# A two-layer graph kernel: edge attributes split tile by tile, batch norm with features on partitions, node slots not cleared

### Which function is being tuned?

```python
# layer 0: row = src, col = dst
filt = silu(edge_attr @ Wf1 + bf1) @ Wf2 + bf2
agg = segment_sum(x[col] * filt, row, N)
h = silu(agg @ Wu1 + bu1) @ Wu2 + bu2
bn = gamma * (h - mean(h, 0)) * rsqrt(var(h, 0) + 1e-5) + beta
x = layernorm(x + (x + bn))
# layer 1
e = relu((x[dst] - x[src]) @ theta_w.T + theta_b + x[src] @ phi_w.T + phi_b)
x = layernorm(x + where(isfinite(m := segment_max(e, dst, N)), m, 0.0))
```

### What does the change do?

The three-way split of the attributes moves into the placing pass: for each tile ScalarE casts, GpSimd subtracts, ScalarE casts again, up to three tiles ahead, into a ring of four buffers `attr_c` whose rows are 128 wide (120 and eight zeros). Batch norm's mean, variance, scale and shift are columns with features on partitions: the sums of squares are first reduced on VectorE, TensorE sums with a one-column right side, and TensorE brings scale and shift back to rows. The six node slots are no longer cleared before their first gather. The first four edge tiles of layer 1 are loaded ahead of the last two node tiles' stores, and the first gather no longer waits for the last stores of `out`. Memsets of the attribute table and the payload cover only what is read.

```diff
-            act.wait_ge(s_attr_in, 48)
-            for j in range(3):
-                for q in range(SPLITS):
-                    wait(act, sort_s[0]["attr_left"], (j - 1) * SPLITS + q + 1 if j else 0)
-                    act.copy(attr_p[:, q * CH:(q + 1) * CH, (0, 3, 5)[j]:(3, 5, 6)[j], :],
...
+                def attr_cast(j):
+                    first, last = ((0, 3), (3, 5), (5, 6))[j]
+
+                    def body(t):
+                        if j == 0:
+                            wait(act, so["attr_bank"], t.n - 3)
+                        else:
+                            act.wait_ge(so["attr_left"], 2 * t.n + j)
+                        to = attr_c[:, t.slot(4), :, first * G:last * G].rearrange("p s (k g) -> p s k g", g=G)
+                        at = attr_s[:, bass.ds(t.n * SUB, SUB), :].rearrange("p s (k g) -> p s k g", k=1)
+                        act.nop(nofuse=True)
+                        act.copy(to, at.to_broadcast([P, SUB, last - first, G])).then_inc(
+                            so["attr_c" if j == 2 else "attr_cast"], 1)
+                    return body
...
-                    pipeline(act, NT, 2, [(2, table_high), (2, lay_out), (1, silu_h1), (0, high_copy), (0, attr_copy),
-                                          (1, last_rows_out)])
+                    pipeline(act, NT, 4, [(3, weights_out), (5, table_high), (5, lay_out), (4, silu_h1), (3, high_copy), (3, attr_copy),
+                                          (4, last_rows_out), (2, attr_cast(2)), (1, attr_cast(1)), (0, attr_cast(0))])
...
-            for j in range(2):
-                for q in range(SPLITS):
-                    pool.wait_ge(sort_s[0]["attr_cast"], j * SPLITS + q + 1)
+            def attr_rest(j):
+                def body(t):
+                    so = sort_s[0]
+                    at = attr_s[:, bass.ds(t.n * SUB, SUB), :]
+                    pool.wait_ge(so["attr_cast"], 2 * t.n + j + 1)
                     pool.nop(nofuse=True)
-                    pool.tensor_tensor(attr_s[:, q * CH:(q + 1) * CH, :], attr_s[:, q * CH:(q + 1) * CH, :],
-                                       attr_p[:, q * CH:(q + 1) * CH, (0, 3)[j], :],
-                                       ALU.subtract).then_inc(sort_s[0]["attr_left"], 1)
+                    pool.tensor_tensor(at, at, attr_c[:, t.slot(4), :, (0, 3)[j] * G:((0, 3)[j] + 1) * G],
+                                       ALU.subtract).then_inc(so["attr_left"], 1)
+                return body
...
-            pipeline(pool, NT, 2, [(0, scatter_payload(0, sort_s[0], sorted0))])
+            pipeline(pool, NT, 4, [(1, attr_rest(1)), (0, attr_rest(0)), (5, scatter_payload(0, sort_s[0], sorted0))])
...
                 def attr_rows(t):
+                    pe.wait_ge(so["attr_c"], t.n + 1)
                     wait(pe, so["attr_t"], t.n)
                     wait(pe, so["filt"], 2 * (t.n - 1))
                     for g in range(SUB):
-                        mm = pe.transpose(attr_bank[0:G * len(PAIRS), g * P:(g + 1) * P],
-                                          attr_p[:, bass.ds(t.n * SUB + g, 1), :, :].rearrange("p a k g -> p (a k g)"),
-                                          ident_b[:, :])
+                        mm = pe.transpose(attr_bank[:, g * P:(g + 1) * P], attr_c[:, t.slot(4), g, :], ident_b[:, :])
...
-                if t.k is None and t.c < SLOTS:
-                    pool.memset(node_d[:, s, :, :], 0.0).then_inc(nd["cleared"], 1)
-                    pool.wait_ge(nd["cleared"], t.c + 1)
...
-            for j, acc in enumerate((acc_d, acc_q)):
-                for g in range(SUB):
-                    mm = pe.matmul(bank[7][:, j * D:(j + 1) * D], ones[:, 0:P], acc[:, g, :],
-                                   start=(g == 0), stop=(g == SUB - 1))
+            def column_sum(to, rows, first, last):
+                for c in range(KC):
+                    for g in range(first, last):
+                        mm = pe.matmul(to[:, c:c + 1], rows(g)[:, c * P:(c + 1) * P], ones[:, 0:1],
+                                       start=(g == first), stop=(g == last - 1))
+                return mm
...
+            bn(dve.tensor_reduce(bn_sum[:, :], acc_q.rearrange("p g d -> p d g"), mybir.AxisListType.X, ALU.add))
...
-            bn(dve.reciprocal(bn_tmp[:, :], bn_tmp[:, :]))
-            bn(dve.tensor_tensor(bn_scale[:, :], bn_tmp[:, :], rows_b[:, 1, :], ALU.mult))
+            bn(dve.reciprocal(left, sd_of))
+            bn(dve.tensor_tensor(scale, left, cols[:, 5, :], ALU.mult))
...
+            def first_edges(t):
+                if t.k is None and t.n == NN - 2:
+                    sp.wait_ge(s_placed1, 1)
+                    for c in range(4):
+                        load_edges(1, l1)(Tile(c))
+
+            pipeline(sp, NN + 1, SLOTS, [(SLOTS - 1, node_stage(store_nodes)), (0, node_stage(load_nodes)),
+                                         (SLOTS - 1, first_edges)])
```

More of the change, by code:

```diff
@@ L106, in build @@
     FAR = 3.0e38
-    BN_STEPS = 16
+    BN_SQUARES, BN_SCALE, BN_PARTS, BN_SHIFT = 1, 8, 15, 16
     NN = N // (P * R)
@@ L160, in build @@
         w_src = sb("w_src", [P, KC, D])
-        cols = sb("cols", [P, 5, KC])
-        rows_b = sb("rows_b", [P, 4, D])
+        cols = sb("cols", [P, 7, KC])
+        rows_b = sb("rows_b", [P, 2, D])
         shift = sb("shift", [P, D])
-        bn_scale = sb("bn_scale", [P, D])
-        bn_shift = sb("bn_shift", [P, D])
+        bn_col = sb("bn_col", [P, 7, KC])
         bn_mean = sb("bn_mean", [P, D])
@@ L169, in build @@
         h0 = bn_tmp
-        bn_sum = sb("bn_sum", [P, 2, D])
+        bn_sum = sb("bn_sum", [P, D])
         key_i = sb("key_i", [P, 2, COLS], I32)
@@ L216, in build @@
         same_row = sb("same_row", [P, 2, TE + 1])
+        attr_c = sb("attr_c", [P, 4, SUB, P], BF16)
         attr_t = sb("attr_t", [P, TE], BF16)
@@ L227, in build @@
         xt2 = h1
-        layer_all = sb("layer_all", [P, max(8 * KC * TE, COLS * 3 * G)])
+        layer_all = sb("layer_all", [P, 8 * KC * TE])
         agg, zt = (layer_all[:, 2 * i * KC * TE:2 * (i + 1) * KC * TE].rearrange("p (s c e) -> p s c e", s=2, c=KC)
@@ L242, in build @@
         has_edge = node_i[:, :, 1, :].bitcast(F32)
-        shift_parts = sb("shift_parts", [P, 3, D], BF16)
-        shift_b = sb("shift_b", [P, 2, D], BF16)
+        shift_parts = sb("shift_parts", [P, KC, 3], BF16)
+        shift_b = sb("shift_b", [3, 2, D], BF16)
         stats = sb("stats", [P, SLOTS, R, 6])
@@ L280, in sort_sems @@
                 "place_found", "place_ready", "pay_ready", "same_digit") + (
-                "attr_cast", "attr_left", "attr_bank", "attr_t", "h1_bank", "h1", "filt_bank", "filt") * (a == 0)} | {
+                "attr_cast", "attr_left", "attr_c", "attr_bank", "attr_t", "h1_bank", "h1", "filt_bank", "filt") * (a == 0)} | {
                     "scattered": [sem(f"scattered{a}_{i}") for i in range(2)]}
@@ L299, in build @@
         s_bn_sd = sem("batch_norm_sd")
-        nd = {k: sem(f"node_{k}") for k in ("index", "cleared", "scaled", "z", "stats", "moments", "spread", "sd",
+        nd = {k: sem(f"node_{k}") for k in ("index", "scaled", "z", "stats", "moments", "spread", "sd",
                                             "inv", "neg", "rows")}
@@ L305, in build @@
         s_pad_row = sem("pad_rows_written")
+        s_out_end = sem("last_node_rows_of_out_stored")
         s_order = sem("order_step")
@@ L355, in _ @@
                 sp.dma_start(tile[:, :, :], w.rearrange("(c p) d -> p c d", p=P)).then_inc(s_w_in, 16)
-            for j, b in enumerate((bf1, bu1, theta_b, phi_b)):
+            for j, b in ((0, bf1), (1, bu1), (2, theta_b), (3, phi_b), (5, gamma), (6, beta)):
                 sp.dma_start(cols[:, j, :], b.rearrange("(c p) -> p c", p=P),
                              allow_slow_non_contiguous=True).then_inc(s_w_in, 16)
-            for j, b in enumerate((bu2, gamma, beta, bf2)):
+            for j, b in enumerate((bu2, bf2)):
                 sp.dma_start(rows_b[:, j, :],
@@ L413, in store_nodes @@
                     to = node_tiles(table)[t.n] if rows == P else table[NN * P * R:N, :].rearrange("(p r) d -> p r d", r=R)
[L414 to L418, removed]
+                    at_end = table is out and t.k is None and t.n > NN - SLOTS
+                    sp.dma_start(to, norm[0:rows, s, 0:r, :]).then_inc(s_out_end if at_end else nd_out[s], 16)
+            def first_edges(t):
[5 more added lines that the diff above has]
+                                         (SLOTS - 1, first_edges)])
+            pipeline(sp, NT, 4, [(0, lambda t: None if t.k is None and t.n < 4 else load_edges(1, l1)(t))])
         @block.gpsimd
@@ L439, in _ @@
             pool.tensor_copy(ones_b[:, :], ones[:, 0:P])
-            pool.memset(attr_s, 0.0).then_inc(s_const, 1)
+            pool.memset(attr_s[:, REST:COLS, :], 0.0).then_inc(s_const, 1)
             pool.memset(wf1_s[:, :], 0.0).then_inc(s_const, 1)
```

(137 more changed lines are left out.)

4 lines of the change are left out of this document (removed).

### Where does the old version spend its time?

How to read it: one execution, slowest core, us unless ns; L and a number is a source line. 1 busy time by engine, 2 the same in 40 slices (tenths; PEclk the granted TensorE clock), 3 DMA queues, 4 the chain that set the end, 5 groups by cost and what they waited for, 6 DMA issues and landing times.

```text
span 2280.5 us, 34017 instructions
## 1 busy us (share of the span) xinstructions
PE 1867.5 (82%) x8275; PEld 1181.5 (52%) x8275; DVE 1568.4 (69%) x4955; ACT 1062.2 (47%) x2235; POOL 1406.9 (62%) x1422
## 2 busy tenths in 40 slices
PE   4899999969999999687878787738788777877874
PEld 3688888856666666433333333325445444554442
DVE  9977777758999999778888888814444444444443
ACT  4133333313343434267777777734444434444442
POOL 6044444454444544377777777647777777777773
PEclk7999999989999999899999999968888888888887
DMA  3011111136666666279999999942333333333331
GB/s 85 15 68 65 65 65 65 65 119 171 177 189 173 187 174 217 67 260 334 342 341 339 337 342 339 318 114 73 85 89 90 93 97 97 96 98 99 99 99 46
DMA packets 242255, 353.15 MB, mean 155 GB/s; under 512 B 109491, under 2 KB 167599, under 8 KB 242086
## 3 DMA queue, kind: packets, MB, share of 16 engines
q1 hardware_dynamic: 149686, 183.15, 25.5%
q0 software_dynamic: 65856, 141.45, 19.5%
q10 hardware_dynamic: 26672, 28.09, 3.7%
HBM read 210.72 MB, written 180.47 MB: 172 GB/s over the span
## 4 chain that ended last, share of the span: by engine, by line
PE 23%; issue 20%; DVE 19%; POOL 17%; DMA 14%; ACT 5%; DVEq 1%; POOLq 1%; SPq 0%; ACTq 0%
POOL gathered_all L491 6%; PE bank L650 5%; POOL layer_all L528 4%; DMA layer_all<-d_sorted,node_i 4%; DMA gathered_all<-in_x_dram,ends_i 4%; POOL out_dram L500 4%; PE bank L817 3%; PE bank L819 3%; POOL node_x_all L491 3%; DVE layer_all L1249 3%; DMA out_dram<-node_x_all 3%; DMA node_x_all<-x_tab,ends_i 2%; PE bank L798 2%; PE bank L579 2%; PE bank L804 2%
## 5 line engine op out<-in xcount | busy, mean ns | idle before, releaser
L528 POOL DMA_INDIRECT layer_all<-d_sorted,node_i x392 | 391.4, 998 | 125.2 <-issue 109.3
L483 POOL DMA_INDIRECT sorted<-pay_t,place_i x196 | 192.9, 984 | 250.2 <-issue 191.9
L491 POOL DMA_INDIRECT gathered_all<-in_x_dram,ends_i x196 | 207.7, 1060 | 216.0 <-DVE ends_i L1185 161.8
L780 PE MATMUL bank<-layer_all,ident 128*128 128x512 f32 x392 | 198.7, 631 | 101.1 <-DVE layer_all L1325 101.0
L1410 DVE TENSOR_TENSOR_SCAN layer_all<-same_row,layer_all,bank 128x512 f32<-128x512 f32 x96 | 122.9, 1280 | 212.8 <-PE bank L819 212.8
L977 ACT ACTIVATE node_x_all<-bank,neg,inv 128x256 f32<-128x256 f32 x392 | 224.5, 573 | 56.6 <-DVE neg L1356 55.8
L500 POOL DMA_INDIRECT out_dram<-layer_all,tail_i x196 | 195.6, 998 | 79.1 <-issue 57.0
L491 POOL DMA_INDIRECT gathered_all<-x_tab,ends_i x196 | 188.4, 961 | 89.2 <-issue 60.1
L979 ACT ACTIVATE layer_all<-bank,neg,inv 128x256 f32<-128x256 f32 x392 | 225.8, 576 | 0.0
L491 POOL DMA_INDIRECT node_x_all<-x_tab,ends_i x196 | 185.2, 945 | 59.7 <-issue 58.2
L817 PE MATMUL bank<-h_xt,w_dst 128*128 128x512 f32 x392 | 217.1, 637 | 0.0
(11 more groups left out here) (188 smaller groups left out, 3753.0 us busy)
## 6 DMA issues: line engine op xcount, KB each, us to landing
node_x_all<-in_x_dram SPq DMA_DIRECT2D x97, 512.0 KB
x_tab<-layer_all SPq DMA_DIRECT2D x97, 512.0 KB, 3.7
out_dram<-node_x_all SPq DMA_DIRECT2D x97, 512.0 KB, 4.9
edge<-sorted SPq DMA_DIRECT2D x49, 520.0 KB, 4.3
d_sorted<-layer_all ACTq DMA_DIRECT2D x49, 512.0 KB, 3.3
layer_all<-d_sorted,node_i POOLq DMA_INDIRECT x392
sorted<-pay_t,place_i POOLq DMA_INDIRECT x196, 2.4
gathered_all<-in_x_dram,ends_i POOLq DMA_INDIRECT x196
```

What stands on the lines that cost most here:

```text
L483: pool.indirect_dma_start(out=table, out_offset=bass.IndirectOffsetOnAxis(ap=place_i[:, s, g:g + 1].bitcast(U32), axis=0), in_=pay_t[:, s, ...
L491: pool.indirect_dma_start(out=to[:, g, :], out_offset=None, in_=table, in_offset=bass.IndirectOffsetOnAxis(ap=idx[g], axis=0)).then_inc(do ...
L528: pool.indirect_dma_start(out=node_d[0:rows, s, j, :], out_offset=None, in_=d_sorted, in_offset=bass.IndirectOffsetOnAxis(ap=node_i[0:rows ...
L780: pe.matmul(z[i], ident[0:rows, 0:rows], node_d[0:rows, s, 2 * i:2 * i + 2, :].rearrange("p a d -> p (a d)"), start=False, stop=True).then ...
```

### How long did it take before?

| what | value |
|---|---|
| median of 3 runs | 2282.22 us (2279.6 to 2284.67) |
| profiled execution | 2282.21 us, span 2280.5 us |
| counting pass, first and last TensorE matmul (L579) | 12.7 to 88.4 us |
| attribute casts (L869), 128 x 560, 1120, 1680 | 657, 1123, 1589 ns (min, median, max) |
| window 100 to 500 us, mostly placing | PE busy 0.93 of it, VectorE 0.73, ScalarE 0.35, GpSimd 0.48 |
| one tile of placing on TensorE, attribute transposes to attribute transposes (L619) | 263.52 to 271.66 us |
| transposes of a tile: L611 (128 columns wide), L619 (120 wide) | 0.38 us, 0.63 us |
| last square added to the sums (L1231) | 948.74 us, 1.22 us long |
| clearing one node slot (L523), then the wait ahead of its gather | 0.95 us, 0.88 us |
| last node rows issued; first gather of layer 1 (L491) | 1490.09 us; 1497.24 us |

### Did it help?

Change in run time: -0.68%.

The changed kernel takes 2266.07 us (median of 4 runs, 2264.32 to 2266.62), the kernel before 2281.77 us beside it: a ratio of 0.9932, 95% interval 0.992 to 0.9944, or 15.7 us gained. The forecast was 2278 us, 4.5 us gained.

The account below looks back on a forecast made before the run. VectorE paces counting; a ring, as much as TensorE, holds placing; gathers would then set the node stage's start. Counting 15, batch norm 10, early loads 2.5, less placing 23: about 4.5 us gained, so 2278 us, range 2262 to 2295.

Parts of the forecast that it names:

- The loss in placing: Placing, 49 tiles: three casts added to ScalarE's turn, less faster transposes, lose net 0.45 to 0.5 us a tile, some 23 us.
- The casts: Placing: ScalarE's three attribute casts between attr_t and tab_hi take about 0.73 us a tile with their overlap.
- the ring: Placing, 8.1 us a tile: VectorE's pay_t, attribute transposes, ScalarE's attr_t and tab_hi, VectorE again; holds pace as much as TensorE.
- what the ring gives back: Placing: full-width attribute transposes return about 0.25 us a tile (0.63 against 0.38).
- Counting: Before placing: without GpSimd subtracting the whole attribute table beside VectorE, counting ends about 15 us earlier.
- batch norm with its gathers: Before the node stage: VectorE's chain some 11 us shorter, gathers without six clearings run ahead; 10 us gained.
- the early edge loads: Handoff to layer 1: the first gather no longer waits until 1497.24 us; 2 to 3 us gained.
- The way to the other side: Placing: casts, waits and GpSimd against VectorE cost 0.9 us a tile, 44 us in all; kernel 2298 us; slower 0.30.

### Why the direction was right and the size too small

**What made the kernel faster.** The kernel gained 15.7 us. The largest part is counting. Before, GpSimd subtracted the whole attribute table between 28.7 and 51.8 us, and VectorE, which sets the pace of counting, took 3.3 us for a tile instead of 1.15. After, placing begins 18.3 us earlier. With the split of the whole table put back, placing began at 90.5 us again and the kernel took 2270.3 us; with the split put back but GpSimd's subtractions left out, placing began at 74.5 us and the kernel took 2254.1 us, with all of ScalarE's casts still in place. So the subtractions beside VectorE cost 16 us. The Trainium skill ("SBUF — State Buffer", Who interferes with whom) says that a VectorE instruction in a two-port mode and a GpSimd instruction share a pair of SBUF ports, that whoever issues first has it for the whole instruction while the other blocks, and that a VectorE instruction with two SBUF inputs contends with a GpSimd instruction that reads SBUF. The trace agrees in the main: a cast of 0.19 us took 1.24, a comparison of two SBUF inputs 1.76 instead of 0.71, both 1.05 us more, and both are short again where GpSimd rests; a second comparison of two SBUF inputs, right behind the cast, kept its 0.55 to 0.58 us. That the cast ran in a two-port mode is not shown by a trace. The longer comparison beside the subtractions, then without them:

```profile
37.35 1.76 DVE L1070 TENSOR_TENSOR msg_hot<-iota_b,twice 128x1024 bf16<-128x1024 bf16 x1
...
74.96 0.71 DVE L1070 TENSOR_TENSOR msg_hot<-iota_b,twice 128x1024 bf16<-128x1024 bf16 x1
```

**The loss in placing was named rightly and sized too large.** The prediction said that placing turns in a ring (VectorE's filter rows, TensorE's transposes of the attributes, ScalarE's attr_t, ScalarE's tab_hi, VectorE again), and that three casts put into it lose 0.45 to 0.5 us a tile, 23 us in all. Placing did lose, but 0.30 us a tile (7.99 to 8.29) and 14.3 us. The casts were sized well: 0.73 forecast, 0.68 measured. Moving only these casts in ScalarE's turn from between attr_t and tab_hi to behind tab_hi brought a tile to 7.82 us and the kernel to 2244.6 us, a ratio to the kernel before of 0.984 against 0.9932: the ring is shown, and where the casts stand in it is worth 0.47 us a tile.

**The step that failed is what the ring gives back.** The prediction took 0.25 us a tile, the transposes' own time, and put it down to their full width. That much came: 0.63 to 0.67 us before, 0.38 after. But this link of the ring reaches from the end of the filter rows to the end of the transposes, and the wait ahead of the first transpose, which the prediction left out, shrank too. The filter rows and the transposes in a tile from the middle of placing, before and after:

```profile
270.14 1.27 DVE L1162 TENSOR_TENSOR pay_t<-bank,rows_b 128x512 f32<-128x512 f32 x2
...
271.66 0.67 PE L619 MATMUL bank<-ident_b,layer_all 128*120 128x128 bf16 x4 [0.33 <-DVE pay_t L1162]
```

```profile
250.88 1.27 DVE L1198 TENSOR_TENSOR pay_t<-bank,rows_b 128x512 f32<-128x512 f32 x2
...
252.30 0.38 PE L630 MATMUL bank<-ident_b,attr_c 128*128 128x128 bf16 x4 [0.52 <-DVE pay_t L1198]
```

The wait fell from 0.25 us (271.41 to 271.66) to 0.15 (252.15 to 252.30), and the link from 0.92 us (271.41 to 272.33) to 0.53 (252.15 to 252.68), by 0.39; 0.68 less 0.39 is the 0.29 to 0.30 that a tile lost. Full width isn't needed for it either. With the attributes 120 wide again but kept in the ring of four buffers, four transposes took 0.41 us, and a tile 8.31 us. The fixed address of a ring slot is enough for the gain (full width with a computed address wasn't run); the tiles of the kernel before that stand outside its loop, 120 wide and with fixed addresses, had shown 0.39 us, and the prediction didn't look at them.

**Counting was sized a little small.** The forecast was 15 us, and placing began 18.3 us earlier. 16 us are the subtractions, and about 2 us a gain that the prediction put at nothing, though the shorter memsets are part of the change: the first matmul of counting came at 10.7 us instead of 12.7, since VectorE's first split of the keys ends when GpSimd's memsets do. With this and the placing term, the forecast is short by 3.3 and 8.7 us, 12.0 in all, against the 11.2 us (15.7 less 4.5) that it missed; the rest lies in layer 0 (1.6 us longer) and layer 1 (1.0 us shorter), which the change leaves alone and which scatter by about as much between runs.

**Batch norm and the handoff to layer 1 came as forecast.** Forecast were 10 us for batch norm with its gathers and 2 to 3 us for the early edge loads; measured were 10.1 us (first scaling 12.5 us ahead, where layer 0 had ended 2.4 us ahead) and 2.8 us. The handoff is read from the marks alone; no run took the early loads back. The prediction's point that batch norm's shorter chain needs the removal of the clearing is shown: with the six slots cleared again, the first scaling came as early (955.7 us), but each of the first gathered tiles took 6.75 us of GpSimd, and the kernel lost about 8 of these 10 us (2273.5 us). The removal alone, with the long chain kept, wasn't tried.

**The way to the other side**, on which casts, waits and GpSimd against VectorE cost 0.9 us a tile, didn't come: in a tile of placing GpSimd's two subtractions fall, by 254.36 to 255.00 us in the trace, beside tab_lo, which took 0.57 us as before. They don't always fall so well: with ScalarE's casts moved behind tab_hi they fell beside VectorE's copy of `parts`, which then took 0.30 us instead of 0.17.

### What carries over to other kernels?

Before work is spread over the tiles of a loop, find the ring that sets the loop's pace, and put the new instructions of an in-order engine where that engine waits, not between two links: here moving the same three casts took 0.68 us out of VectorE's wait and 0.47 us off a tile. A serial chain and the transfers behind it have to be shortened together. Look for the instructions of the same kind at a loop's fixed-address head and tail: they price a rewrite before it is made.

### What did the runs show that was not expected?

VectorE's first split of the keys (an operation on the whole key table ahead of counting) is held up for as long as GpSimd's memsets follow each other. The timelines of the kernel before and after:

```profile
3.78 3.35 POOL L440 MEMSET node_x_all<- 128x3920 f32 x1
4.76 4.45 DVE L1039 TENSOR_SCALAR part_i<-key_i 128x196 int32<-128x196 int32 x1 [1.11 <-DMA key_i<-in_src_dram]
...
7.70 1.39 POOL L443 MEMSET pay<- 128x1568 f32 x1
```

```profile
3.78 1.55 POOL L444 MEMSET node_x_all<- 128x1760 f32 x1
4.74 2.39 DVE L1075 TENSOR_SCALAR part_i<-key_i 128x196 int32<-128x196 int32 x1 [1.09 <-DMA key_i<-in_src_dram]
...
6.19 0.83 POOL L448 MEMSET pay<- 128x392 f32 x1
```

It ends at 9.21 us, 0.12 after the last memset's 9.09, and at 7.13 us, 0.11 after 7.02. Its sister instruction of the same shape takes 0.44 us. Memsets shortened for other reasons thus brought 2 us at the head of the kernel. The Trainium skill ("SBUF — State Buffer", Who interferes with whom) says that whoever issues first has the shared ports for the whole instruction while the other blocks. Here VectorE's instruction ended only behind the last of a row of memsets, so it was held up by more than one instruction; that the shared ports are the reason is argued, not shown.

Transposes with a computed address cost more only at 120 columns: 0.63 to 0.67 us for four, against 0.38 at 128 columns, also computed, and 0.39 to 0.41 at 120 columns with a fixed address. The 128 columns are those of another table. In the kernel before, a weight load takes 129 ns at 120 columns and 97 at 128, and with a computed address a register instruction of 46 ns goes with each at either width, so that instruction alone doesn't explain it. Why the two must meet isn't settled by these runs.
